# Attention outputs by rows with the denominators as a 129th column, and sums of squares by ScalarE from a copy by rows

## The diff under test

The attention outputs are computed with rows of queries on the partitions: each 128 x 128 block of exponentials is the stationary operand, and V with a column of ones (129 columns) the moving one, so that the denominators stand in the 129th column. VectorE no longer adds up exponentials; it takes the reciprocal of the 129th column, multiplies, and TensorE transposes the result back. Role 0 has four attention chunks instead of three. For the other rows a second copy of them, by rows (`x_rows`, f32), is loaded by SyncE in quarters of 512 KB, and ScalarE's Square sums over the free axis; VectorE's `sums` and TensorE's `squares` and `den` are gone.

```diff
...
 LOW = [(0, 4), (4, 3), (7, 3)]
 HIGH = [(10, 3), (13, 3)]
 ROLES = [
-    Role(0, 10, LOW, LOW, 56, list(range(10)) + [8, 9], 20, (6, 12, 20), 28, 32, 3),
-    Role(1, 16, LOW + HIGH, HIGH, 48, list(range(16)), 26, (6, 10, 14, 21, 25), 38, 5, 7),
+    Role(0, 10, LOW, LOW, [(0, 2), (2, 2), (4, 3), (7, 3)], 56, list(range(10)) + [8, 9], 20, (6, 12, 20), 28, 32, 3),
+    Role(1, 16, LOW + HIGH, HIGH, HIGH, 48, list(range(16)), 26, (6, 10, 14, 21, 25), 38, 5, 7),
...
             def store_o(a):
-                for c in range(r.nq):
-                    c0, c1 = r.cols(c)
-                    sp.wait_ge(a_on, r.nq * a + c + 1)
+                for c in range(r.na):
+                    c0, c1 = r.acols(c)
+                    sp.wait_ge(m_rd, r.muse(a + 1, r.nv + c) + 1)
                     sp.dma_start(out=ofm_st[a, :, c0:c1], in_=b.on[c][:, 0:c1 - c0]).then_inc(o_st[c], 16)
 
             def load_o(last):
...
+            def load_quarters(n0, n1):
+
+                for n in range(n0, min(n1, 4 * r.nct)):
+                    if n >= 2:
+                        sp.wait_ge(c_sq, n - 1)
+                    sp.dma_start(out=b.xr[n % 2][:],
+                                 in_=x_rows[n // 4, :, n % 4 * 1024:(n % 4 + 1) * 1024]).then_inc(q_ld[n % 2], 16)
+
+
+            load_quarters(0, 2)
             for a in range(NH - 1):
+                load_quarters(8 * a + 2, 8 * a + 6)
                 store_o(a)
+                load_quarters(8 * a + 6, 8 * a + 10)
...
                     po.wait_ge(c_mm, len(r.scored) + c)
-                    po.wait_ge(c_sq, 4 * c)
                 po.dma_start(out=b.xc[:], in_=x_cent[c]).then_inc(x_ld, 16)
...
             def av(a, n):
                 c, j = r.steps[n]
-                t0, nt = r.own[c]
+                t0, nt = r.att[c]
                 m = r.nst * a + n
-                d = r.nq * a + c
+                d = r.na * a + c
                 pe.wait_ge(a_exp, m + 1)
-                if r.diag[n]:
-                    pe.wait_ge(a_msk, r.ndiag[-1] * a + r.ndiag[n])
                 if n == 0:
                     pe.wait_ge(m_rd, r.muse(a, r.nv - 1) + 1)
+                    pe.wait_ge(v_one, 2)
                 if j == 0 and d >= 2:
-                    pe.wait_ge(a_on, d - 1)
-                e0, e1 = max(j - t0, 0) * 128, nt * 128
-                pe.matmul(o_ps[d % 2][:, e0:e1], b.vb[a % 2][:, j * 128:(j + 1) * 128], b.eb[m % 4][:, e0:e1],
-                          start=(j == 0), stop=(j == t0 + nt - 1), skip_group_check=True).then_inc(a_av, 1)
-
-            def den(a, c):
-                w = 128 * r.own[c][1]
+                    pe.wait_ge(a_nrm, d - 1)
+
+                for k in range(nt - 1, max(j - t0, 0) - 1, -1):
+                    if j == t0 + k:
+
+                        pe.wait_ge(a_msk, r.ndiag[-1] * a + r.ndiag[n])
+                    ins = pe.matmul(o_ps[d % 2][:, VW * k:VW * k + 129], b.eb[m % 4][:, k * 128:(k + 1) * 128],
+                                    b.vb[a % 2][:, j, 0:129], start=(j == 0 and k == nt - 1), stop=(j == t0 + k),
+                                    skip_group_check=True)
+                ins.then_inc(a_av, 1)
+
+            def otrans(a, c):
                 pe.wait_ge(m_rd, r.muse(a + 1, r.nv + c))
-                pe.wait_ge(a_hl, r.nq * a + c + 1)
-                pe.matmul(m_ps[:, 0:w], ones[:], b.hi[:, 0:w], start=True, stop=False)
-                pe.matmul(m_ps[:, 0:w], ones[:], b.lo[:, 0:w], start=False, stop=True).then_inc(a_den, 1)
+                pe.wait_ge(a_nrm, r.na * a + c + 1)
+                for k in range(r.att[c][1]):
+                    ins = pe.transpose(mt_ps[:, k * 128:(k + 1) * 128], b.ont[:, k * 128:(k + 1) * 128], ident[:])
+                ins.then_inc(o_tr, 1)
 
             def scores(c, s):
                 if s == 0:
                     pe.wait_ge(x_ld, 16 * (c + 1))
 
-                    if c < 2:
+                    if c == 0:
                         pe.wait_ge(c_in, r.nob)
                     else:
-                        pe.wait_ge(c_rd, c - 1)
+                        pe.wait_ge(c_rd, c)
                 c0 = c % 2 * 256
                 for kc in range(4 * s, 4 * s + 4):
                     ins = pe.matmul(c_ps[:, c0:c0 + NCL + 1], b.xcv[:, kc, :], b.ccv[:, kc, :],
                                     start=(kc == 0), stop=(kc == NKC - 1), skip_group_check=True)
                 if s == 7:
                     ins.then_inc(c_mm, 1)
-
-            def squares(c):
-                pe.wait_ge(c_hl, 2 * c + 2)
-                c0 = c % 2 * 256 + NCL + 1
-                for q in range(8):
-                    p = b.p_hi if q < 4 else b.p_lo
-                    ins = pe.matmul(c_ps[:, c0:c0 + 1], p[:, q % 4 * 128:(q % 4 + 1) * 128], ones[:, 0:1],
-                                    start=(q == 0), stop=(q == 7), skip_group_check=True)
-                ins.then_inc(c_ms, 1)
...
                     for c, e in enumerate(r.ends):
                         if s == e + 5:
-                            den(a, c)
+                            otrans(a, c)
...
+            dv.memset(b.vb[0][:, :, 128:129], 1.0).then_inc(v_one, 1)
...
-            def sums(c, q):
-
-                dv.wait_ge(c_sq, 4 * c + q + 1)
-                dv.reduce_sum(b.part[:, q * 128:(q + 1) * 128], b.sq[q % 2][:].rearrange("p (k t) -> p t k", k=8),
-                              axis=AX.X).then_inc(c_pt, 1)
-                if q == 3:
-                    dv.wait_ge(c_pt, 4 * c + 4)
-                    if c > 0:
-                        dv.wait_ge(c_ms, c)
-                    dv.tensor_copy(b.p_hi[:], b.part[:]).then_inc(c_hl, 1)
-                    dv.wait_ge(c_hl, 2 * c + 1)
-                    dv.tensor_tensor(b.p_lo[:], b.part[:], b.p_hi[:], ALU.subtract).then_inc(c_hl, 1)
+                dv.tensor_copy(cst[:, 4 + j:5 + j], c_ps[:, c0 + NCL:c0 + NCL + 1]).then_inc(c_rd, 1)
 
             def batch_var(g):
                 dv.wait_ge(c_rd, 4 * g + 4)
-                ms = cst[:, 4:12].rearrange("p (j v) -> p v j", v=2)
-                chain(dv.tensor_tensor(cst[:, 12:16], ms[:, 0, :], ms[:, 0, :], ALU.mult))
-                dv.scalar_tensor_tensor(cst[:, 12:16], ms[:, 1, :], 1.0 / DM, cst[:, 12:16],
+                dv.wait_ge(c_sq, 16 * g + 16)
+                chain(dv.reduce_sum(cst[:, 8:12], ssq[:].rearrange("p (j q) -> p j q", q=4), axis=AX.X))
+                chain(dv.tensor_tensor(cst[:, 12:16], cst[:, 4:8], cst[:, 4:8], ALU.mult))
+                dv.scalar_tensor_tensor(cst[:, 12:16], cst[:, 8:12], 1.0 / DM, cst[:, 12:16],
...
-            def take(a, n):
-
+            def mask(a, n):
                 c, j = r.steps[n]
-                t0, nt = r.own[c]
                 m = r.nst * a + n
-                d = r.nq * a + c
                 e = b.eb[m % 4]
-                e0, e1 = max(j - t0, 0) * 128, nt * 128
+                e0 = (j - r.att[c][0]) * 128
                 dv.wait_ge(a_exp, m + 1)
-                if r.diag[n]:
-                    dv.tensor_tensor(e[:, e0:e0 + 128], e[:, e0:e0 + 128], tri[:], ALU.mult).then_inc(a_msk, 1)
-                    dv.wait_ge(a_msk, r.ndiag[-1] * a + r.ndiag[n])
-                if j == 0:
-                    dv.tensor_copy(b.acc[d % 2][:, 0:e1], e[:, 0:e1]).then_inc(a_acc, 1)
-                else:
-                    dv.wait_ge(a_acc, m)
-                    dv.tensor_tensor(b.acc[d % 2][:, e0:e1], b.acc[d % 2][:, e0:e1], e[:, e0:e1],
-                                     ALU.add).then_inc(a_acc, 1)
-
-            def split(a, c):
-                d = r.nq * a + c
-                w = 128 * r.own[c][1]
-                dv.wait_ge(a_acc, r.nst * a + r.ends[c])
+                dv.tensor_tensor(e[:, e0:e0 + 128], e[:, e0:e0 + 128], tri[:], ALU.mult).then_inc(a_msk, 1)
+
+            def normalise(a, c):
+
+                d = r.na * a + c
+                nt = r.att[c][1]
+                o3 = o_ps[d % 2][:, 0:VW * nt].rearrange("p (t v) -> p t v", v=VW)
+                on3 = b.ont[:, 0:128 * nt].rearrange("p (t v) -> p t v", v=128)
+                dv.wait_ge(a_av, r.nst * a + r.ends[c])
+                dv.reciprocal(b.rcp[:, 0:nt], o3[:, :, 128]).then_inc(a_rcp, 1)
+                dv.wait_ge(a_rcp, d + 1)
                 if d > 0:
-                    dv.wait_ge(a_den, d)
-                dv.tensor_copy(b.hi[:, 0:w], b.acc[d % 2][:, 0:w]).then_inc(a_hi, 1)
-                dv.wait_ge(a_hi, d + 1)
-                dv.tensor_tensor(b.lo[:, 0:w], b.acc[d % 2][:, 0:w], b.hi[:, 0:w], ALU.subtract).then_inc(a_hl, 1)
-
-            def normalise(a, c):
-                d = r.nq * a + c
-                w = 128 * r.own[c][1]
-                dv.wait_ge(a_den, d + 1)
-                dv.reciprocal(b.rec[:, 0:w], m_ps[:, 0:w]).then_inc(m_rd, 1)
-                dv.wait_ge(m_rd, r.muse(a + 1, r.nv + c) + 1)
-                dv.wait_ge(a_av, r.nst * a + r.ends[c])
+                    dv.wait_ge(o_tr, d)
```

(111 more changed lines are left out.)

## What the kernel has to compute

```python
xn = _layernorm(x, axis=-1)
x = x + _L0_attn_ref(xn, ...) + _L0_ffn_ref(xn, ...)
# attention: 32 heads of 128
qkv = hidden_states @ w_attn + b_attn
scores = jnp.einsum('bqhd,bkhd->bhqk', q, k) * SCALE
scores = jnp.where(causal[None, None], scores + bias[None], -jnp.inf)
attn = jax.nn.softmax(scores, axis=-1)
out = jnp.einsum('bhqk,bkhd->bqhd', attn, v).reshape(B, S, HIDDEN)
return out @ w_proj + b_proj
# second branch: 64 clusters; a cluster counts if any row of all 8192 hits it
dots = jax.nn.softmax(x @ centroids.T / TEMPERATURE, axis=-1)
hits = dots > THRESHOLD
query_sel = jnp.any(hits, axis=1)
cluster_sel = jnp.any(hits, axis=0)
row_sel = cluster_sel[assignments]
dense = x @ weight.T + bias
out = jnp.where(query_sel[:, None] & row_sel[None, :], dense, 0)
```

## The kernel as it stood

| | us |
|---|---|
| time before, median of 3 runs (3436.05 to 3494.76) | 3436.61 |
| span of the profiled execution, slowest core (6) | 3436.6 |
| even cores 0, 2, 4, 6 | 3428.0, 3429.2, 3431.4, 3436.6 |
| odd cores 1, 3, 5, 7 | 3409.7, 3408.3, 3409.9, 3408.5 |
| TensorE busy, core 6 | 3163.3 (92%) |
| VectorE busy, core 6 | 1629.0 (47%) |
| ScalarE busy, core 6 | 940.0 (27%) |
| chain of waits, core 6: TensorE, VectorE, ScalarE | 77%, 12%, 2% |

### One profiled run, no edit

The page is one execution under the profiler, slowest core; times in us unless marked ns, Lnnn a source line. Parts: engine busy times, 40 slices in busy tenths (PEclk is TensorE's granted clock), DMA queues, the critical chain, the costliest instruction groups (busy, mean ns, idle before and its releaser), DMA issues.

```text
span 3436.6 us, 57237 instructions; the slowest of 8 cores (3408.3 to 3436.6 us)
## 1 busy us (share of the span) xinstructions
PE 3163.3 (92%) x20003; PEld 1778.9 (52%) x20196; DVE 1629.0 (47%) x2654; ACT 940.0 (27%) x1665; POOL 369.3 (11%) x700
## 2 busy tenths in 40 slices
PE   2799999989998999899999999999999999999999
PEld 2555455545555555455555555555455555555555
DVE  5556666676666665766566656443222221111111
ACT  3334443444333433333333333222111110000000
POOL 0010111111011101110110111001011111111110
PEclk8899999999999999999999999999999999999999
DMA  6454544454445454545554554337766667766664
GB/s 188 112 90 77 92 77 84 76 92 78 80 78 92 76 83 78 84 77 89 79 83 77 90 79 68 56 61 190 185 138 138 138 136 152 136 141 134 138 138 99
DMA packets 162477, 357.41 MB, mean 104 GB/s; under 512 B 18704, under 2 KB 47376, under 8 KB 154896
## 3 DMA queue, kind: packets, MB, share of 16 engines
q0 software_dynamic: 100224, 226.54, 42.9%
q1 hardware_dynamic: 61968, 127.12, 11.5%
HBM read 527.65 MB, written 52.43 MB: 169 GB/s over the span
## 4 chain that ended last, share of the span: by engine, by line
PE 77%; DVE 12%; issue 6%; DMA 2%; ACT 2%; SPq 1%; DVEq 0%; ACTq 0%
PE g_ps L517 69%; DVE rec L870 5%; DVE part L807 3%; PE o_ps L603 2%; PE s_ps L587 2%; PE c_ps L623 1%; DMA xh<-x_ln 1%; ACT sq L1077 1%; DVE p_hi L813 1%; DMA y_st<-fb 1%; SPq L375 1%; DVE p_lo L815 1%; DVE eb L847 1%; DVE bnst L767 1%; DMA cstage<-cent_t 0%
## 5 line engine op out<-in xcount | busy, mean ns | idle before, releaser
L517 PE MATMUL g_ps<-xn_lo,w_b 128*128 128x384 bf16 (+1 forms) x6080 | 1184.0, 346 | 10.5 <-ACT fb L1069 7.0
L517 PE MATMUL g_ps<-xn_lo,w_a 128*128 128x384 bf16 (+1 forms) x6080 | 1182.3, 345 | 4.0 <-issue 0.7
L517 PEld LDWEIGHTS g_ps<-xn_lo,w_b 128*128 128x128 bf16 x6144 | 586.6, 98 | 470.7 <-issue 20.3
L517 PEld LDWEIGHTS g_ps<-xn_lo,w_a 128*128 128x128 bf16 x6144 | 585.6, 98 | 461.5 <-issue 10.5
L1057 ACT ACTIVATE eb<-s_ps,btab 128x128 bf16<-128x128 f32 (+2 forms) x944 | 404.7, 460 | 789.6 <-PE o_ps L603 450.1
L807 DVE TENSOR_REDUCE part<-sq 128x128 f32<-128x1024 bf16 x224 | 425.8, 1911 | 37.8 <-ACT sq L1077 36.6
L853 DVE TENSOR_TENSOR acc<-acc,eb 128x384 f32<-128x384 f32 (+2 forms) x576 | 282.4, 490 | 185.8 <-ACT eb L1057 127.1
L453 POOL DMA_DIRECT2D w_a<-w_all x320 | 169.8, 531 | 1467.0 <-PE g_ps L517 1444.2
L453 POOL DMA_DIRECT2D w_b<-w_all x320 | 169.7, 531 | 1362.3 <-PE g_ps L517 1314.3
L870 DVE RECIPROCAL rec<-m_ps 128x384 f32<-128x384 f32 (+1 forms) x96 | 270.7, 2820 | 59.1 <-PE m_ps L611 59.1
L603 PE MATMUL o_ps<-eb,vb 128*128 128x384 bf16 (+3 forms) x672 | 205.5, 306 | 97.7 <-DVE eb L847 97.7
(11 more groups left out here) (89 smaller groups left out, 1426.8 us busy)
## 6 DMA issues: line engine op xcount, KB each, us to landing
w_a<-w_all POOLq DMA_DIRECT2D x320, 256.0 KB, 5.7
w_b<-w_all POOLq DMA_DIRECT2D x320, 256.0 KB, 5.9
xc<-x_cent POOLq DMA_DIRECT2D x56, 1024.0 KB, 10.4
xh<-x_ln SPq DMA_DIRECT2D x40, 512.0 KB, 5.7
y_st<-fb SPq DMA_DIRECT2D x32, 640.0 KB, 7.1
fb<-y_st SPq DMA_DIRECT2D x32, 640.0 KB, 4.8
xres<-xoT SPq DMA_DIRECT2D x64, 192.0 KB, 3.7
outT<-fb SPq DMA_DIRECT2D x64, 192.0 KB, 3.3
```

The source lines that it names most:

```text
L517: ins = pe.matmul(g_ps[jb % 2][:, 0:128 * n], wring[t % 2][:, kc * 128:(kc + 1) * 128], src[:, kc, c0:c0 + 128 * n], start=(kc == 0), stop ...
```

## Timing with the edit

Slower: a run takes 6.6% more time than it did.

The changed kernel takes 3656.34 us (median of 4, 3646.94 to 3689.05) against 3436.33 us for the kernel before on the same chip: ratio 1.0663, 95% interval 1.0578 to 1.0747, so 6.6% slower. Both kinds of core grew: the odd ones from 3409 to about 3641 us, the even ones from 3431 to about 3511 us, and the odd cores now set the end.

What follows compares the result with a forecast made beforehand. TensorE was taken to bound both kinds of core. Odd cores: 3409 - 35 (waits) - 45 (dropped matmuls) + 21 (transposes, attention matmuls) = 3350, plus 180 of stalls = 3530 us, range 3420 to 3610.

Steps and rivals of the forecast that it cites:

- The forecast chain: Odd core, steps 34 to 36: the last store delays quarter 8a+6, its square delays an eviction, TensorE waits; 180 us over 24 heads.
- the length of the stall: TensorE's wait before step 36 on an odd core: a 9 us chain, 1.4 covered by step 35, about 7.5 us per head.
- the landing: Arrival of a 512 KB quarter: 5.7 us at the kernel's start, rather 6.5 beside a load of xc.
- base: Odd core's time before the stall is added: 3409 - 35 - 45 + 21 = 3350 us.
- the sum without the stall: Odd core with waits and dropped matmuls subtracted, transposes and attention matmuls added: 3409 - 35 - 45 + 21 = 3350 us.
- the term of 35 us for waits that go: Odd core: TensorE's waits for the mask and for the split of the sums vanish, 35 us.
- The estimate of 10 us for more and shorter attention matmuls: Attention outputs on an odd core: one column in 129 more, with more, shorter matmuls, adds an estimated 10 us.
- Even cores: Same chain as odd cores, but covered by three steps; they end near 3390 us.
- The strongest way to the other side: Quarters land in time or the eviction isn't held: odd cores 3350 us, 2.5% faster; chance of over 2% faster 0.13.

## Review

### Why the kernel is 6.6% slower, and where the prediction was off

**The cause.** A queue that issues in order held a load behind a store it had nothing to do with. SyncE issued two quarters of `x_rows` only after the store of the last attention chunk, whose data came in step 35 of an odd core (a step is eight projection matmuls of TensorE). ScalarE asked for the first of them, to square it, in step 30, and its next eviction stood behind that square, and TensorE's step 36 behind that eviction. TensorE stood 24 times for 9.6 us (229.9 us) on an odd core and 28 times for 8.5 us (237.8 us) on an even one, and ran at half clock behind each stall. With nothing moved but these two issues, ahead of the last store, the kernel took 3363 to 3367 us instead of 3647: the stalls were gone and the changed kernel was 2% faster than the kernel before.

**Right: the mechanism and the path.** The forecast chain (transposes, copy, issue, landing, square, eviction, TensorE) stands in the trace step by step, with odd cores setting the end. The direction followed from it. The size did not: 3530 us were forecast, 94 us slower, and the kernel came out 220 us slower.

**Wrong: the length of the stall.** The prediction put it at 7.5 us: 0.8 for transposes and copy, 6.5 for the landing, 1.7 for square and eviction, less 1.4 of work done meanwhile. On average over the 24 stalls of an odd core the four are 1.4, 8.1, 1.8 and 1.6 us, which gives the 9.6 measured. So the landing was mis-sized most, by 1.6 of the 2.1 us, and transposes and copy by 0.6. With the 1 MB load of `xc`, which is issued 2 us earlier, left out for all tiles but the first, the stall was 5.9 instead of 9.6 us. So that load accounts for 3.7 us, where the prediction had allowed 0.8 for it (without the load the square began 4.4 us after the issue, where the prediction had started from 5.7). Two quarters were also issued together; what the second adds to the first wasn't measured alone.

**Wrong: no term for the clock.** A stall of this kind is long enough for the granted clock to fall to 0.50, and it stays there for 4.2 us of work after the stall on average. That costs 2.1 us for each stall; all that a head lost beyond its stall is 2.2 us, 53 us on an odd core, and the prediction's sum had none of it. Together a stalled head lost 11.8 us and not 7.5; 24 times the difference is 103 us. That and a base 10 to 15 us too low make up the gap between 3530 us and the profiled 3645, and put the time outside the range, whose upper end was 3610.

**Nearly right: the sum without the stall.** It gave 3350 us for an odd core; with the two loads ahead of the last store the odd cores stood at 3359 to 3365. What was off is the term of 35 us for waits that go: one wait of 10 us, TensorE for the mask at the start of the attention, was counted in it, and it stayed (10.1 us before, 10.3 after). The estimate of 10 us for more and shorter attention matmuls was about right. In a late head 81 of them start 57 ns apart and take 4.6 us, where 29 wider ones took 4.4: 0.2 us for each of 32 heads, or 6 us.

**Even cores.** They were forecast near 3390 us, with the stall covered by three steps and without a sum, and ended at 3512: free of stalls they come down to 3212, and 28 stalls of 8.5 us with their half clock add 300. Their chain holds two squares ahead of the eviction that TensorE needs, where the forecast gave them the odd cores' chain, with one.

**The strongest way to the other side,** quarters that land in time, is what the kernel with the two loads ahead of the last store shows: 2% faster, where 2.5% had been named.

**Not a cause:** the 100 MB that the second copy adds on an odd core. With no quarters loaded at all the kernel took 3371 us, against 3363 to 3367 with all of them loaded ahead of that store.

### What to carry to other kernels

When a load is added to a queue that issues in order, write down for each issue the step that releases it and the step that needs its data; a load with an early reader doesn't belong behind a store with a late writer. A wait on an engine that is 31% busy can still stop TensorE, if an eviction comes next in that engine's order. To price a stall, take the landing beside whatever else is issued at that moment, not the median, and add what the half clock behind the stall costs.

### What the runs showed of the hardware

- The cost of the half clock hardly depends on the stall's length: 2.2 us for each stall of 9.6 us, 2.3 for each of 5.9.
- The same 512 KB load landed in 4.6 us at the median over the kernel; 2 us behind a load of 1 MB by the other queue, and with another 512 KB issued along with it, it was used 8.3 us after its issue on average (23 issues) and 10.05 at the longest, and 4.4 on average with the 1 MB load left out.
- Attention matmuls of 129 columns, each with a 128 x 128 load of its own, began 57 ns apart, and one of 384 columns 163 ns before the next. So the 81 of a head cost 4.6 us, little more than the 4.4 of the 29 with up to 384 columns that they replace.
